# A four-layer Flamingo block: a new order of the work, and a second softmax that is not divided

## The chip, the cores and the metric

The kernel runs on one core of a Trainium2 chip. A core has five engines with one instruction queue each: TensorE (PE, with its weight loads PEld), VectorE (DVE), ScalarE (ACT), GpSimd (POOL) and SyncE (SP), which issues most transfers. Within a queue the order is the written one; between queues only semaphores order the work. The metric is the device time of one execution, in microseconds (us).

## The reference

The input x has 32 sequences of 64 rows of 128 columns, here 16 tiles of 128 rows. Four layers are added to x in turn, each on a LayerNorm of x and times the tanh of a gain.

```python
x = x + jnp.tanh(g_xattn[0]) * _L0_xattn_ref(ctx_1024, ctx_1024, _layernorm(x), mask, rel_bias)
x = x + jnp.tanh(g_ffn[0]) * _L0_ffn_ref(_layernorm(x), gate_w, expert_w)
x = x + jnp.tanh(g_xattn[1]) * _L1_xattn_ref(_layernorm(x), ctx_1024, ctx_1024, W1, b1, W2, b2, gamma, beta)
x = x + jnp.tanh(g_ffn[1]) * _L1_ffn_ref(_layernorm(x), w_gate, w_up, w_down)
```

The first is attention with 16 heads and softplus in place of the exponential, the second a mixture of eight experts with the best two, the third single-head attention followed by its own LayerNorm, a small two-layer network and another LayerNorm, and the fourth a gated feed-forward network whose operands are rounded to FP4 in blocks of 16. The change touches the third and the fourth most:

```python
att = jax.nn.softmax(scores, axis=-1)
V_att = jnp.einsum('bru,bud->brd', att, V)
X = layer_norm(Q + V_att)                      # gamma * (x - mu) / sqrt(var + 1e-6) + beta
ffn = jnp.maximum(X @ W1 + b1, 0.0) @ W2 + b2
return layer_norm(ffn + X)
...
scale = jnp.max(jnp.abs(xb), axis=-1, keepdims=True) / 6.0
scale = jnp.maximum(scale, jnp.float32(1e-12))
xn = xb / scale
idx = jnp.searchsorted(_MID, jnp.abs(xn))
q = _GRID[idx] * jnp.sign(xn) * scale
```

## The kernel before

The 16 tiles go through two passes. The first pass does layers one and two, the second layers three and four. Both are software pipelines written out by hand: each engine has one function step1(s) and one step2(s), and in step s it works on several tiles at different stages, tile s + n for a stage that lies n steps ahead. step2 runs 17 steps behind step1 (AHEAD), so that from step 9 to step 18 both passes are in work. Within a step every piece of work has a place between 0 and 2, given by a yield, and `woven` merges the two functions by these places, engine by engine. The places set only the order in each engine's queue; what an instruction waits for is a semaphore.

First pass, by tile: LayerNorm of x for the query (ScalarE, L477), its transpose (TensorE, L687), the copy into a block form (L513), scores in two halves (L635), bias (VectorE, L905), exponential and logarithm (ScalarE, L521, L525), w (VectorE, L984), values (TensorE, L643), the division by the sums and the sum into x (VectorE, L918 to L923, L1022), statistics and norm (VectorE L1031, L1040; GpSimd L325 to L333; ScalarE), the transpose, the experts' products in two groups of four (TensorE, L676 and L694), the choice of two experts (VectorE L966 to L978, GpSimd L359 to L374), four experts added by VectorE (L900) and four scaled by ScalarE (L496) and added by GpSimd (L379, L381, L355).

Second pass, by tile: statistics of x, norm, q2 (ScalarE, L557); its transpose and the scores; sm, the negated scores with their maximum (VectorE, L1135); pr, the exponentials with their sum (ScalarE, L585); their transpose; the product with the values; xr, that product divided by the sum plus q2 (VectorE, L1078 and L1109); statistics and norm of xr; xh (ScalarE, L591), its transpose, the two-layer network, z; statistics and norm of z; zh, zg, x2b and x3, the new x (ScalarE L596, GpSimd L434 to L444); statistics and norm of x3; v (ScalarE, L574); FP4 of v: block maxima, two clamped scales, reciprocal, scaling (VectorE, L840 to L856), absolute value (ScalarE, L607), two rounding steps (VectorE, L860, L865), the scale back (vq, GpSimd, L347); gate and up products, tanh, ha, hh; FP4 of hh in the same way (hq on GpSimd); the down product and the output.

Three of the norms of the second pass (of x, xr and z, of tiles t + 7, t + 4 and t + 3) are done together by GpSimd, in one round of four instructions on three columns: variance plus epsilon, negated mean, power of -0.5, product. The norms ahead of layers two and four are each done alone, by the same four instructions on one column. GpSimd works through the second pass in the order: norm of x3, round, hq, zg and x3, x2b, vq.

## Time and profile before

The heading figures come from three timed runs and one profiled execution.

| what | value |
|---|---|
| median of 3 runs | 254.04 us (253.76 to 254.65) |
| profiled execution | 256.75 us |
| its span, first to last instruction | 254.9 us |
| TensorE, matmul busy | 194.3 us, 76% |
| VectorE busy | 212.8 us, 83% |
| GpSimd busy | 177.6 us, 70% |
| ScalarE busy | 170.9 us, 67% |
| mean granted TensorE clock | 0.921 |

A row of the timeline is one instruction: its start, its duration, engine, line, operation, output from inputs, and in square brackets how long the engine had been idle before it and who ended that. A row of the groups gives the total busy time and the mean duration in ns of all instructions of a line and shape. In the chain of waits a row is a piece of work that the end of the run depended on. Durations of neighbours on an engine may overlap a little.

### The profile page before, as it was taken

How to read it: one execution, taken by the hardware profiler on the slowest of the kernel's cores; microseconds unless marked ns; L12 is line 12 of the kernel's file. 1: busy time of each engine (PE TensorE's matmuls, PEld its weight loads, DVE VectorE, ACT ScalarE, POOL GpSimd, SP SyncE). 2: the span in 40 equal slices, each digit the busy share in tenths (PEclk: the TensorE clock that was granted, in tenths of full speed). 3: DMA queues.
4: the chain of work that ended last, by engine and by line, in shares of the span. 5: the costliest groups of instructions: out<-in, count | busy, mean ns of one | idle time of the engine just before them, and what ended most of it. 6: DMA issues, size and time to landing. Idle time of an engine off the chain costs nothing.

```text
span 254.9 us, 4823 instructions
## 1 busy us (share of the span) xinstructions
PE 194.3 (76%) x987; PEld 142.6 (56%) x987; DVE 212.8 (83%) x855; ACT 170.9 (67%) x488; POOL 177.6 (70%) x451
## 2 busy tenths in 40 slices
PE   0795797699999898967596597777766777766583
PEld 0585674587778576645353265555555555544362
DVE  4388999977899999996648699999998999988760
ACT  6565467673988879765666867777777787764431
POOL 3207137763579777999989888888888889988411
PEclk9998789957999999999869959999999999988977
DMA  6999998200000000000000000000000000000000
GB/s 189 343 332 278 328 283 301 95 1 3 0 0 4 1 0 1 4 0 0 1 0 5 0 0 0 13 13 10 12 13 13 10 10 12 14 12 10 12 10 21
DMA packets 11148, 15.00 MB, mean 59 GB/s; under 512 B 1520, under 2 KB 6128, under 8 KB 10992
## 3 DMA queue, kind: packets, MB, share of 16 engines
q1 hardware_dynamic: 10688, 14.65, 17.8%
q8 instruction: 8, 0.13, 0.2%
q14 instruction: 20, 0.16, 0.2%
q10 hardware_dynamic: 432, 0.05, 0.1%
HBM read 13.65 MB, written 1.05 MB: 58 GB/s over the span
## 4 chain that ended last, share of the span: by engine, by line
POOL 34%; DVE 31%; issue 17%; PE 10%; ACT 6%; POOLq 1%; DMA 1%; DVEq 0%; ACTq 0%
POOL ln L329 11%; DVE y L905 5%; PE S L635 3%; POOL ln L326 3%; POOL ln L325 3%; DVE w L984 3%; POOL ln L333 2%; POOL hq L347 2%; DVE x_all L900 2%; DVE vn L856 2%; POOL psum L379 2%; DVE hs L840 2%; PE M L694 1%; POOL x2b L444 1%; DVE o_s L923 1%
## 5 line engine op out<-in xcount | busy, mean ns | idle before, releaser
L329 POOL TENSOR_TENSOR ln<-ln,neghalf 128x1 f32<-128x1 f32 (+1 forms) x52 | 43.3, 832 | 4.3
L643 PE MATMUL Y<-vblk,w 128*128 128x72 f32 x256 | 37.3, 295 | 3.4 <-DVE o_s L923 3.4
L643 PEld LDWEIGHTS Y<-vblk,w 128*128 128x128 f32 x256 | 35.4, 214 | 3.7 <-issue 3.7
L635 PE MATMUL S<-qexp,kexp 128*128 128x128 f32 (+1 forms) x128 | 33.6, 397 | 3.3 <-DVE y L905 2.0
L325 POOL TENSOR_TENSOR ln<-mv,eps 128x1 f32<-128x1 f32 (+1 forms) x52 | 14.8, 285 | 26.0 <-DVE mv L1040 22.2
L635 PEld LDWEIGHTS S<-qexp,kexp 128*128 128x128 f32 x128 | 26.3, 230 | 6.9 <-issue 4.1
L905 DVE SCALAR_TENSOR_TENSOR y<-S,kneg,rab 128x256 f32<-128x256 f32 x64 | 22.3, 410 | 3.3 <-PE S L635 2.8
L900 DVE SCALAR_TENSOR_TENSOR x_all<-M,wf,x_all 128x128 f32<-128x128 f32 x64 | 21.8, 341 | 3.5 <-PE M L676 1.5
L694 PE MATMUL M<-weT,xT 128*128 128x512 f32 x32 | 19.1, 682 | 7.3 <-ACT part L496 7.3
L513 ACT ACTIVATE qexp<-S 32x128 f32<-32x128 f32 x64 | 17.0, 265 | 3.8 <-PE S L687 3.3
L676 PE MATMUL M<-weT,xT 128*128 128x512 f32 x32 | 18.1, 650 | 1.8 <-DVE x_all L900 1.8
L789 PE MATMUL Y<-guT,xqT 128*128 128x352 f32 x32 | 15.8, 579 | 4.5 <-ACT xqT L563 4.3
L347 POOL TENSOR_TENSOR hq<-hn,hs 128x352 f32<-128x352 f32 x16 | 12.6, 786 | 8.3 <-DVE hn L865 8.3
L496 ACT ACTIVATE part<-M,wf 128x128 f32<-128x128 f32 x64 | 18.1, 365 | 0.2
L521 ACT ACTIVATE ex<-y 128x768 f32<-128x768 f32 x16 | 13.5, 843 | 6.6 <-DVE y L905 6.2
L462 ACT ACTIVATE xh<-xr,ln 128x128 f32<-128x128 f32 x16 | 7.9, 492 | 12.5 <-POOL ln L333 12.5
L462 ACT ACTIVATE xn<-x_all,ln 128x128 f32<-128x128 f32 x16 | 7.9, 491 | 11.2 <-POOL ln L333 11.2
L333 POOL TENSOR_TENSOR ln<-ln 128x1 f32<-128x1 f32 (+1 forms) x52 | 11.8, 227 | 4.1
L525 ACT ACTIVATE ex<-ex 128x768 f32<-128x768 f32 x16 | 13.5, 843 | 0.5
L803 PE MATMUL M<-downT,hqT 128*128 128x128 f32 x96 | 13.6, 278 | 0.0
L984 DVE SCALAR_TENSOR_TENSOR w<-ex,y 128x512 f32<-128x512 f32 x16 | 10.9, 684 | 3.0 <-ACT ex L525 2.9
L796 PE MATMUL M<-guT,xqT 128*128 128x352 f32 x32 | 13.4, 503 | 0.0
(158 smaller groups left out, 605.5 us busy)
## 6 DMA issues: line engine op xcount, KB each, us to landing
vblk<-in_values SPq DMA_DIRECT2D x16, 288.0 KB, 4.2
kexp<-in_keys SPq DMA_DIRECT2D x16, 256.0 KB, 4.1
kT_all<-in_ctxT SPq DMA_DIRECT2D x1, 1024.0 KB, 8.5
out_x<-out_s SPq DMA_DIRECT2D x16, 64.0 KB, 1.5
x_all<-in_x SPq DMA_DIRECT2D x1, 768.0 KB, 8.4
w<-in_ffn_w SPq DMA_DIRECT2D x1, 576.0 KB, 7.0
weT<-in_expertT SPq DMA_DIRECT2D x1, 512.0 KB, 6.5
x_all<-in_x SPq DMA_DIRECT2D x1, 192.0 KB, 4.5
```

The lines of the kernel that those rows point to most:

```text
L325: pool.tensor_tensor(ln[:, par, 0, rows], mv[:, par, rows, 1], eps[:, rows], ALU.add).then_inc(ve_s, 1)
L329: pool.tensor_tensor(ln[:, par, 1, rows], ln[:, par, 0, rows], neghalf[:, rows], ALU.pow).then_inc(rstd_s, 1)
L347: pool.tensor_tensor(dst.rearrange("p (b k) -> p b k", k=BLK), n.rearrange("p (b k) -> p b k", k=BLK), scale.unsqueeze(2).to_broadcast([P, ...
L496: last = act.activation(part[:, p, e - DVE_E, :], M1[:, (e - 4) * D:(e - 3) * D], ACT.Copy, scale=wf[:, p, e:e + 1])
L513: last = act.activation(qexp[GW * g:GW * g + GW, p, g, :], S[GW * g:GW * g + GW, 2, 0:P], ACT.Copy, scale=float(HD) ** -0.5)
L635: mm = pe.matmul(S[:, b, c0:c0 + G * n], kexp[:, t, 2 * b + half, :], qexp[:, p, :, SEQ * b + q0:SEQ * b + q0 + n], start=True, stop=True)
L643: mm = pe.matmul(Y[:, c], w[:, p, half, g, :], vblk[:, t, half, g, :], start=(half == 0), stop=(half == 1), skip_group_check=True)
L676: pe.matmul(M0[:, :], xT[:, p, :], weT[:, 0:4, :].rearrange("p e d -> p (e d)"), start=True, stop=True)\
L694: pe.matmul(M1[:, :], xT[:, p, :], weT[:, 4:8, :].rearrange("p e d -> p (e d)"), start=True, stop=True)\
L900: dve.scalar_tensor_tensor(out=x_all[:, t, :], in0=M0[:, e * D:(e + 1) * D], scalar=wf[:, p, e:e + 1], in1=x_all[:, t, :], op0=ALU.mult, o ...
L905: return dve.scalar_tensor_tensor(out=y[:, p, 2 * c0:2 * c0 + 2 * G * n].rearrange("p (g b q) -> p g b q", g=G, b=2)[:, :, b, :], in0=S[:, ...
L984: dve.scalar_tensor_tensor(out=w[:, p, 0].rearrange("p g c -> p (g c)"), in0=ex[:, p, 0:G * P], scalar=SP_CAP, in1=y[:, p, 0:G * P], op0=A ...
```

## The change

The second softmax is not divided. With the sum s of the exponentials, LayerNorm((values / s) + q2) with epsilon e is the same as LayerNorm(values + s x q2) with epsilon e x s x s. ScalarE multiplies q2 by s (q2s) and writes the scaled epsilon; TensorE adds q2s to the values in PSUM by a product with the identity matrix; the reciprocal and xr are gone, and the statistics and xh read the sum from PSUM. The transposed exponentials move from bank S to bank T.

The FP4 stages clamp the block maximum once, where they made two clamped scales; the factors 6 and 1/6 go into the scaling, which becomes a scalar_tensor_tensor, and into copies that ScalarE makes anyway.

The two single norms of GpSimd take the negated mean into the last instruction: variance, power, and one tensor_scalar with the power as scalar.

The order of every engine's work in both passes is new, and some stages change their step: the experts' products are issued a step later in TensorE's own count, the first query a step earlier in ScalarE's (ahead of the tanh of the gains and of the table load that follows it), x2 two steps earlier. In the first pass TensorE goes through a step as: first experts, scores first half, transposes, values, logits, values, scores second half, other experts. VectorE: statistics, expert, y of the first half, expert, maximum, expert, the sums, index, division, w, the sum into x, y of the second half, expert. The setup of the weights stays in its steps. The diff, cut to its core:

```diff
-        FIRST1, LAST1 = -5, TILES - 1 + 3
-        FIRST2, LAST2 = -8, TILES - 1 + 1
+        FIRST1, LAST1 = -6, TILES - 1 + 1
+        SETUP = -5
+        FIRST2, LAST2 = -8, TILES - 1 + 3
...
+            def row_norm(mv, ln, p, row, t, ve_s, rstd_s, nmr_s):
+                pool.tensor_tensor(ln[:, p, 0, row:row + 1], mv[:, p, row, 1:2], eps[:, row:row + 1], ALU.add)\
+                    .then_inc(sig[ve_s], 1)
+                pool.wait_ge(sig[ve_s], t + 1)
+                pool.tensor_tensor(ln[:, p, 1, row:row + 1], ln[:, p, 0, row:row + 1], neghalf[:, 0:1], ALU.pow)\
+                    .then_inc(sig[rstd_s], 1)
+                pool.wait_ge(sig[rstd_s], t + 1)
+                pool.tensor_scalar(ln[:, p, 3, row:row + 1], mv[:, p, row, 0:1], ln[:, p, 1, row:row + 1], -1.0, ALU.mult,
+                                   ALU.mult).then_inc(sig[nmr_s], 1)
...
             def step2(s):
-                yield 0.00
+                yield 0.19
+                for t, p in tile(s + 1):
+                    pool.wait_ge(sig["v_q"], t + 1)
+                    freed(pool, sig["xqT_ready"], t, 2)
+                    unscaled(vq[:, p, :], vn[:, p, :], vs[:, p, 1, :], sig["v_xq"])
+                yield 0.46
                 for t, p in tile(s + 2):
                     freed(pool, sig["v_ready"], t, 2)
                     pool.wait_ge(sig["mv3"], t + 1)
...
+                    row_norm(mv[1], ln[1], p, 0, t, "ve3", "rstd3", "nmr3")
+                yield 0.66
+                for t, p in tile(s + 3):
+                    if at(t, 0):
+                        pool.wait_ge(sig["gains_ready"], 2)
+                    freed(pool, sig["x3_ready"], t, 2)
+                    pool.tensor_tensor(x2b[:, p, :], x_all[:, t, :], tbeta[:], ALU.add).then_inc(sig["x2b_ready"], 1)
+                yield 0.67
                 if round_of(s) is not None:
...
+                    act.activation(q2s[:, p, :], q2[:, p, :], ACT.Copy, scale=soft[:, p, 1:2]).then_inc(sig["q2s_ready"], 1)
+                    if round_of(t - AHEAD_B) >= 2:
+                        act.wait_ge(sig["ve2"], 2 * (round_of(t - AHEAD_B) - 1))
+                    act.activation(epsR[:, (t - AHEAD_B) % 2, 2:3], soft[:, p, 1:2], ACT.Square, scale=1e-3).then_inc(sig["epsB_ready"], 1)
...
+                    pe.wait_ge(sig["q2s_ready"], t + 1)
+                    pe.wait_ge(sig["prT_saved"], t + 1)
+                    freed(pe, sig["xh_ready"], t, 1)
+                    pe.matmul(S[:, 2, 384:512], ident[:], q2s[:, p, :], start=True, stop=False)
+                    pe.matmul(S[:, 2, 384:512], prT[:, p, :], ctx_all[:, t, :], start=False, stop=True).then_inc(sig["vatt_ready"], 1)
...
                     def scales():
-                        dve.wait_ge(steps_s, 5 * t + 1)
-                        dve.tensor_scalar(s[:, 1, :], s[:, 0, :], -1 / (6 * f), -1e-12, ALU.mult, ALU.min)\
-                            .then_inc(steps_s, 1)
-                        dve.tensor_scalar(s[:, 2, :], s[:, 0, :], TIE / 6, 1e-12 * f * TIE, ALU.mult, ALU.max)\
-                            .then_inc(steps_s, 1)
+                        dve.wait_ge(steps_s, 4 * t + 1)
+                        dve.tensor_scalar(s[:, 1, :], s[:, 0, :], 6e-12 * f, None, ALU.max).then_inc(steps_s, 1)
...
                     def scaled():
-                        dve.wait_ge(steps_s, 5 * t + 4)
-                        dve.tensor_tensor(blocks(n), blocks(src), each(s[:, 3, :]), ALU.mult).then_inc(steps_s, 1)
+                        dve.wait_ge(steps_s, 4 * t + 3)
+                        dve.scalar_tensor_tensor(out=blocks(n), in0=blocks(src), scalar=6 / TIE, in1=each(s[:, 2, :]),
+                                                 op0=ALU.mult, op1=ALU.mult).then_inc(steps_s, 1)
...
-                    dve.scalar_tensor_tensor(out=xr[:, p, :], in0=S[:, 2, 384:512], scalar=soft[:, p, 2:3], in1=q2[:, p, :], op0=ALU.mult,
-                                             op1=ALU.add).then_inc(sig["xr_ready"], 1)
...
+                for t, p in tile(s + 4):
+                    row_stats(2, p, S[:, 2, 384:512], "vatt_ready", t, "statsB")
```

## Rows read from the trace of the kernel before

**Rows 1.** The page, busy us of each engine with its share of the span.

```profile
PE 194.3 (76%) x987; PEld 142.6 (56%) x987; DVE 212.8 (83%) x855; ACT 170.9 (67%) x488; POOL 177.6 (70%) x451
```

**Rows 2.** Stretches: length, busy us of PE, PEld, DVE, ACT, POOL, clock, DMA.

```profile
48.00:64.00 16.00, 14.60 (x57) 10.98 (x58) 12.01 (x50) 9.81 (x28) 9.65 (x26) 0.68 0.01 2
...
88.00:100.00 12.00, 11.15 (x67) 8.39 (x66) 11.55 (x46) 10.20 (x30) 8.82 (x25) 1.00 0.00 1
...
112.00:125.00 13.00, 8.65 (x48) 5.41 (x47) 9.16 (x42) 6.40 (x23) 11.98 (x33) 1.00 0.00 0
...
163.00:176.60 13.60, 9.99 (x58) 7.49 (x58) 13.27 (x57) 10.22 (x33) 11.14 (x27) 1.00 0.04 11
```

**Rows 3.** The chain that ended last: start us, us, what.

```profile
82.19 0.69 DVE w L984
...
94.09 0.69 DVE w L984
...
149.24 0.78 POOL ln L329
...
203.94 0.82 POOL ln L329
...
222.89 0.82 POOL ln L329
```

**Rows 4.** Timeline of one second-pass step: start us, us, engine, operation.

```profile
157.13 0.39 POOL L325 TENSOR_TENSOR ln<-mv,eps 128x3 f32<-128x3 f32 x1
...
158.91 0.79 POOL L347 TENSOR_TENSOR hq<-hn,hs 128x352 f32<-128x352 f32 x1
...
159.14 0.71 DVE L856 TENSOR_TENSOR vn<-v,vs 128x128 f32<-128x128 f32 x1
...
159.91 0.46 POOL L434 TENSOR_TENSOR zg<-zh,tgamma 128x128 f32<-128x128 f32 x1 [0.21 <-ACT zh L462]
...
160.86 0.46 POOL L444 TENSOR_TENSOR x2b<-x_all,tbeta 128x128 f32<-128x128 f32 x1
...
161.38 0.28 DVE L932 BATCH_NORM_STATS2 st<-x_all 128x6 f32<-128x128 f32 x1
...
161.54 0.40 POOL L347 TENSOR_TENSOR vq<-vn,vs 128x128 f32<-128x128 f32 x1 [0.23 <-DVE vn L865]
...
161.59 0.39 DVE L845 TENSOR_SCALAR hs<-hs 128x22 f32<-128x22 f32 x1
...
162.06 0.31 DVE L1109 SCALAR_TENSOR_TENSOR xr<-S,soft,q 128x128 f32<-128x128 f32 x1
...
162.28 0.19 POOL L325 TENSOR_TENSOR ln<-mv,eps 128x1 f32<-128x1 f32 x1 [0.34 <-DVE mv L1103]
...
163.90 0.39 POOL L325 TENSOR_TENSOR ln<-mv,eps 128x3 f32<-128x3 f32 x1
```

**Rows 5.** Groups by line: busy us, mean ns, idle before.

```profile
L1078 DVE RECIPROCAL soft<-soft 128x1 f32<-128x1 f32 x16 | 2.4, 152 | 0.0
...
L847 DVE TENSOR_SCALAR hs<-hs 128x22 f32<-128x22 f32 x16 | 2.7, 166 | 0.0
...
L932 DVE BATCH_NORM_STATS2 st<-S 128x6 f32<-128x128 f32 x16 | 4.6, 288 | 2.1 <-PE S L779 2.1
...
L374 POOL TENSOR_SCALAR wf<-u,top,tanh_g 128x8 f32<-128x8 f32 x16 | 5.9, 366 | 1.7
...
L333 POOL TENSOR_TENSOR ln<-ln 128x1 f32<-128x1 f32 (+1 forms) x52 | 11.8, 227 | 4.1
...
L496 ACT ACTIVATE part<-M,wf 128x128 f32<-128x128 f32 x64 | 18.1, 365 | 0.2
...
L470 ACT ACT_TABLE_LOAD x1 | 1.3, 1283 | 0.0
```

**Rows 6.** Timeline of the drain, VectorE, as Rows 4.

```profile
239.34 0.29 DVE L856 TENSOR_TENSOR vn<-v,vs 128x128 f32<-128x128 f32 x1
...
240.00 0.29 DVE L860 SCALAR_TENSOR_TENSOR vn<-vm,vn 128x128 f32<-128x128 f32 x1
```

More of the change, by code:

```diff
@@ new lines, in step2 @@
+                yield 0.14
+                for t, p in tile(s + 2):
+                    act.wait_ge(sig["nmr2"], round_of(t - AHEAD_C) + 1)
+                    freed(act, sig["zg_ready"], t, 2)
+                    normed(zh[:, p, :], S[:, (1, 3)[p], 0:D], ln[1], (t - AHEAD_C) % 2, 3, sig["zh_ready"])
+                yield 0.29
+                for t, p in tile(s + 1):
+                    act.wait_ge(sig["v_steps"], 4 * t + 4)
+                    freed(act, sig["v_q"], t, 2)
+                    act.activation(vm[:, p, :], vn[:, p, :], ACT.Abs, scale=ROUND).then_inc(sig["v_abs"], 1)
@@ L542, in step2 @@
+                yield 0.46
                 for t, p in tile(s + 5):
@@ L732, in step2 @@
                 yield 0.00
-                for t, p in tile(s + 3):
+                for t, p in tile(s + 2):
                     pe.wait_ge(sig["xh_ready"], t + 1)
@@ L767, in step2 @@
                     pe.matmul(S[:, (1, 3)[p], 0:D], xxT[:, p, :], ident[:], start=True, stop=False)
-                yield 0.33
-                for t, p in tile(s + 1):
+                yield 0.18
+                for t, p in tile(s):
                     pe.wait_ge(sig["v_xq"], t + 1)
@@ L973, in step1 @@
                     dve.max_index(idx[:, p, :], m8[:, p, :], logits).then_inc(sig["idx_ready"], 1)
+                yield 0.47
+                for t, p in tile(s + 2):
+                    dve.wait_ge(sig["den_ready"], t + 1)
+                    dve.reciprocal(den[:, p, 1], den[:, p, 0]).then_inc(sig["rden_ready"], 1)
+                yield 0.47
+                for t, p in tile(s):
                     dve.wait_ge(sig["idx_ready"], t + 1)
@@ L1126, in step2 @@
-                yield 0.63
-                for t, p in tile(s + 3):
-                    round_stats(3, t, p, "statsC", "mvC")
-                yield 0.78
-                for t, p in tile(s + 5):
+                for t, p in tile(s + 4):
                     if at(t, 0):
@@ new lines, in step2 @@
+                yield 0.60
+                for t, p in tile(s + 1):
+                    fp4_v(t, p).add()
+                yield 0.60
+                for t, p in tile(s):
+                    dve.wait_ge(sig["h_ready"], t + 1)
+                    fp4_h(t, p).largest()
+                yield 0.60
+                for t, p in tile(s + 1):
+                    fp4_v(t, p).take_off()
+                yield 0.60
+                for t, p in tile(s + 2):
+                    row_stats(0, p, x_all[:, t, :], "x3_ready", t, "statsD")
@@ new lines, in step2 @@
+                yield 0.65
+                for t, p in tile(s):
+                    freed(dve, sig["h_xq"], t, 2)
+                    fp4_h(t, p).scales()
+                yield 0.65
+                for t, p in tile(s + 2):
+                    dve.wait_ge(sig["statsD"], t + 1)
+                    freed(dve, sig["nmr3"], t, 2)
+                    dve.bn_aggr(mv[1][:, p, 0, :], st[1][:, p, 0, :]).then_inc(sig["mv3"], 1)
+                yield 0.68
+                for t, p in tile(s):
+                    fp4_h(t, p).inverse()
@@ new lines, in step2 @@
+                yield 0.68
+                for t, p in tile(s + 4):
+                    row_stats(2, p, S[:, 2, 384:512], "vatt_ready", t, "statsB")
+                yield 0.68
+                for t, p in tile(s):
+                    fp4_h(t, p).scaled()
+                yield 0.74
+                for t, p in tile(s + 3):
+                    row_stats(3, p, S[:, (1, 3)[p], 0:D], "z_ready", t, "statsC")
+                yield 0.85
+                for t, p in tile(s + 4):
+                    round_stats(2, t, p, "statsB", "mvB")
@@ L1166, in _ @@
+                yield 0.99
+                for t, p in tile(s + 3):
+                    round_stats(3, t, p, "statsC", "mvC")
             both_passes(step1, step2)
```

597 lines of the change are left out of this document (266 added, 331 removed).

## The prediction, made before the change was run

> **What bounds the kernel now.** I read the page's busy shares first. VectorE is the busiest engine at 83%, GpSimd and TensorE follow at 70% and 76% [rows 1], so no engine fills the span and the stages have to be taken apart. The table of stretches does that [rows 2]. At 88 to 100 us, in the first pass, VectorE works 11.55 of 12.00 us and TensorE 11.15. At 112 to 125, where the passes overlap, GpSimd works 11.98 of 13.00 and VectorE only 9.16. At 163 to 176.6, in the second pass, VectorE works 13.27 of 13.60 and GpSimd 11.14. At 48 to 64 TensorE was granted 0.68 of its clock, a mix of its levels of 1.2 and 2.4 GHz, and worked 14.60 of 16.00 us.
>
> The chain of waits gives the length of a step. In the first pass w at 82.19 and 94.09 are two steps apart: 5.95 us each. In the second pass the power of x3's norm runs from 149.24 to 203.94 in eight steps, 6.84 each (stretch A), and on to 222.89 in three, 6.32 each (stretch B) [rows 3].
>
> The timeline of one step of stretch A shows what closes the loop [rows 4]. GpSimd's round norm starts at 157.13 and the next at 163.90, 6.77 later. Between them lie the round norm (1.78 to hq's start), hq 0.79, zg with x3 0.95 (159.91 to 160.86), x2b 0.46, vq 0.40 and the norm of x3 1.62 (162.28 to 163.90): 6.00 of work. The rest, 0.77, is waits: 0.21 for ScalarE's zh, 0.23 for VectorE's vn, 0.34 for VectorE's mv. VectorE is all but full meanwhile, so stretch A goes at VectorE's pace, with GpSimd 0.8 behind it.
>
> **The change part by part.** *VectorE's removals.* Per tile of the second pass go xr (0.31 [rows 4]), the reciprocal of the softmax sum (0.152) and one clamp in each of the two FP4 stages (0.166 for h; v's are as short) [rows 5]. Neighbours on VectorE overlap: the statistics at 161.38 last 0.28 and the next starts after 0.21 [rows 4]. So each removal frees its duration less some 0.08: 0.23 + 0.07 + 0.09 + 0.09 = 0.48 us a step. The statistics of the sum now read PSUM: 288 ns for the row from PSUM [rows 5], 0.28 for one from SBUF [rows 4], so nothing. The scaling becomes a scalar_tensor_tensor with the same two inputs; alone on the machine the old form and a scalar_tensor_tensor of the same size both take 0.29 [rows 6], so nothing. VectorE's step falls from 6.77 to 6.77 - 0.48 = 6.3, and to 6.1 if its idle time (13.60 - 13.27, so 0.17 in each of two steps [rows 2]) goes too.
>
> *GpSimd's fused shift.* Two of three norms per tile lose the negated mean and end in one tensor_scalar with a per-partition scalar. No such row exists at this size. The plain shift takes 227 ns; the one tensor_scalar with pointer scalars, wf, 366 [rows 5]. The dropped instruction lay mostly in the time in which the power waits for the variance, so I credit 0.15 and charge between 0 and 0.14: a gain of 0.0 to 0.15 a norm, taken as 0.1 since the new operand is one column wide, like the shift's.
>
> *GpSimd's new order.* x2b moves from between x3 and vq to behind the norm of x3, and vq to ahead of it. The path x3, its statistics, the two mv steps, norm cannot be shortened by an order: now the statistics start at 161.38 and the norm at 162.28, 0.90 later [rows 4]; one clamp less makes 0.82, and some 0.05 lies between x3's end and the statistics. In that 0.87 GpSimd now has vq, 0.40, alone, and idles 0.47; before it had x2b as well. So its loop is 6.00 - 0.10 + 0.47 = 6.37 if the other two waits close, 6.9 if zh's 0.21 and the 0.34 stay in another form, and 5.9 if the path shortens to vq's length. I take 6.35, just above VectorE's 6.1 to 6.3. What is late next is the same norm: v, and all of VectorE's work on it, queues behind it.
>
> *Sum for the second pass.* Stretch A: 8 x (6.84 - 6.35) = 3.9 us less. Stretch B, already on GpSimd's loop at 6.32: nothing.
>
> *ScalarE and TensorE.* ScalarE gets the copy q2 times the sum (at most 365 ns by the copy with a per-partition scale [rows 5]) and a square of one column, less than that: under 0.7 us a step. It worked 10.22 of 13.60 in stretch A [rows 2], 5.1 of 6.8, so its cover is 1.7 now and 0.6 at 6.35. Beyond that it would be the bound. TensorE gets one more 128-column product; it worked 9.99 of 13.60 [rows 2]: hidden. New waits: the sum in PSUM frees its place only when xh has read it (before, when xr had), so TensorE's product for the next tile waits for xh, with hid, z and the score product queued behind it and VectorE's statistics waiting for those. xh comes early in ScalarE's step, right behind the round norm, and the next round norm is 5 us off (158.91 to 163.90 [rows 4]): nothing, and one ScalarE operation of 0.37 a step if ScalarE is late. The round norm also waits for the scaled epsilon, made a step earlier: nothing.
>
> *First pass.* Its work is the same; only the order moves. On TensorE the first four experts' product now comes behind the second half of the scores and the other experts' product, and the first half of the next scores directly behind it. VectorE's y on these scores stands behind four short instructions (expert, statistics, mv, expert: under 1 us), about what the four score products take. Between 0 and 0.3 us a step could be waited; I take 0.07 in ten steps, nearest to none, because TensorE has 0.85 us of 12.00 free [rows 2]: +0.7.
>
> *Overlap.* GpSimd paces it. vq leaves one of its steps (0.40) and some six norms give 0.1 each: -1.0; by the same rows it could be 0 to -2.
>
> *Start and end.* The first tile's q stands ahead of tanh and of a table load, 1.28 us [rows 5], that now lies in the chain to the first scores. VectorE's statistics of the rest of x follow anyway; between 0 and 0.9, taken as 0.3. The drain of the last tile loses one clamp in each of two stages: -0.2. No load or store moves on SP's queue.
>
> Sum: -3.9 - 1.0 + 0.7 + 0.3 - 0.2 = about -4.0. The profiled execution took 256.75 (span 254.9, 1.85 around it), 2.7 above the median of 254.04, so it becomes 252.7 and the median 250.0.
>
> *A collision weighed.* vn's scaling takes 0.71 at 159.14, inside GpSimd's hq of 158.91 to 159.70 [rows 4], and 0.29 at 239.34 where GpSimd is idle [rows 6]. The clamp at 161.59 takes 0.39 inside vq, 0.22 above its like. The sum above leaves these collisions as they are.
>
> The Trainium skill, "Advanced Engine Details and Errata", section GPSIMD Details, says that the two engines share a read and a write interface and conflict when the VectorE instruction has two SBUF inputs. By that rule the whole-width FP4 steps, the x2 and x3 sums and the scalings exclude each other, and any new order only moves the collisions; the trace agrees in both places named. A result of its own follows from it, the third rival.
>
> **The rivals.** (1) *The wait closes.* If the scaling and the clamp no longer collide (0.42 + 0.22 less), VectorE needs 5.5, the path from x3 to the norm shortens, and GpSimd's 5.9 sets the step: 8 x 0.94 + 3 x 0.42 = 8.8 instead of 3.9, 245.1 us. For it: both collisions are with GpSimd operations that move. Against: hq and vq stay next to the same VectorE work.
>
> (2) *The norm behind x3 eats the gain: slower.* GpSimd's loop at its upper end, 6.9: 8 x 0.06 + 3 x 0.58 = 2.2 us more in the second pass in place of 3.9 less, 250.0 + 6.1 = 256.1. The place is the wait between x3 and its norm, the price 0.55 a step above my value, and it decides from a step of 6.70 on, the mean of the eleven before. For it: the filler x2b is taken out of that wait. Against: with both fillers GpSimd waited 0.34 there all the same [rows 4], so VectorE, which gets shorter, was the late one.
>
> (3) *One collision more.* A VectorE instruction that now runs alone falls beside a GpSimd one, 0.42 a step by vn's two rows, on the loop: 11 x 0.42 = 4.6, 254.6: no change. This is the rule's own outcome.
>
> (4) *TensorE's clock.* In 48 to 64 VectorE got 12.01 us of work done in 16.00, where 88 to 100 does 11.55 in 12.00 [rows 2]: 3.5 us lost. If the new order avoids that stretch, 246.5; if it meets one more, 253.5.
>
> That the change doesn't do what it says can only be for the fused shift; this is its 0.0.
>
> **How the numbers follow.** Forecast, 247 to 253: 0.45. Rival 1: 0.19. Rival 2: 0.18. Rival 3: 0.10. Rival 4: 0.04 each way. 0.3% is 0.76 us, about what a measurement of this kernel can tell from no change, so the same is 253.3 to 254.8. Faster: 0.45 + 0.19 + 0.04 = 0.68; same: 0.10 + 0.04 = 0.14; slower: 0.18. The likeliest gives 250.0. The range reaches below rival 1 and to the foot of rival 2, 243.5 to 255.8.
>
> **What would show it.** Right: steps of 6.2 to 6.5 between the powers of x3's norm in the second pass; GpSimd idle about half a us ahead of each, for VectorE's mv; ScalarE under 6 us a step; first-pass steps of 5.95 to 6.1; GpSimd full in the overlap. Wrong: a second-pass step over 6.7 or under 6.0; a first-pass step over 6.3 with TensorE at full clock; VectorE waiting for TensorE's sum; a longer chain up to the first w than the 0.9 us allowed.

## The result, and the profile after

The changed kernel takes 244.11 us (243.24 to 244.87, four runs); the kernel before, run beside it, 254.34 (253.76 to 255.51). The ratio is 0.960 (95% interval 0.956 to 0.965): 10.2 us less, where 4.0 were forecast. In a later comparison (number 13 below) it was 246.69 against 254.70, ratio 0.972 (0.962 to 0.982): 8.0 us less. So a difference of 3 us between two changed kernels is read from their traces below and not from their ratios. The time lies inside the range given, at its low end, and near the first rival's 245.1; the sum was wrong in its size. Where some executions of a kernel took over 1.5% more than its fastest, the ratios leave them out and the medians do not.

The profiled execution took 243.24 us, with a span of 241.4. The page's busy times and granted clock (in tenths of full speed, 40 slices), for [rows 1]:

```profile
PE 193.0 (80%) x1019; PEld 141.7 (59%) x1019; DVE 200.1 (83%) x790; ACT 175.4 (73%) x520; POOL 170.2 (70%) x422
...
PEclk9998595999999999997999579999999999997997
```

VectorE lost 12.7 us of work and still has the same share of a shorter span. Three stretches, for [rows 2] (length, busy us of PE, PEld, DVE, ACT, POOL, clock, DMA): first pass, overlap, second pass.

```profile
68.00:108.00 40.00, 37.38 (x215) 27.65 (x213) 38.12 (x161) 32.53 (x89) 33.87 (x85) 1.00 0.01 2
108.00:140.00 32.00, 24.00 (x99) 15.36 (x99) 18.71 (x92) 23.62 (x82) 28.80 (x77) 0.84 0.00 1
...
177.00:202.00 25.00, 21.03 (x127) 15.29 (x126) 22.99 (x93) 21.11 (x74) 21.84 (x49) 1.00 0.04 12
```

In the second pass VectorE works 92% of the time and GpSimd 87%: no engine is full. For a table by stage I take the starts of two VectorE instructions from each trace, w (one per tile in the first pass) and hh_ (one per tile in the second). The third line is number 12 below, the kernel before with a third buffer of q2; its first pass and second-pass order are those of the kernel before.

```
                       first w  w0-w8  w8-w15  w15-hh0  hh0-hh15  rest   span   second-pass step
before, profiled       13.19    56.96  42.20   33.74    98.89     9.92   254.9  6.78, some 6.32 to 7.73
after, profiled        13.56    53.66  40.46   31.84    91.82    10.06   241.4  6.19
before, q2 in three    13.29    53.27  42.18   33.59   100.36    10.11   252.8  6.78
```

The first line holds a step of 9.85 us between w6 and w7 that the third has not (5.83). It lies in the low-clock stretch of [rows 2], 48 to 64 us, where the third line's trace was granted 1.00; no other trace of this first pass has it. Against the third line the gain is 1.3 us in the first pass, 1.8 in the overlap and 8.5 in the second pass. The overlap is the least certain of the three: a second trace of the changed kernel (number 13) took 32.74 there, so its gain is 0.9 to 1.8.

What a step of the second pass waits for is in the chain of waits of the changed kernel (start us, us, what; one round of the loop, from round norm to round norm, takes two steps):

```profile
175.57 0.89 POOL ln L334
...
177.12 0.30 ACT vm L563
177.42 0.36 ACT xh L470
177.82 0.34 PE S L772
178.18 0.47 ACT xxT L575
178.69 0.49 PE S L787 x2
179.18 0.33 PE M L795 x3
...
179.84 0.33 PE S L817 x2
...
180.41 0.15 DVE mv L957
...
180.95 0.46 DVE hn L879
...
182.63 0.52 DVE ha L1131
...
183.77 0.45 DVE vn L879
...
184.98 0.15 DVE hs L866
...
185.21 0.19 DVE mv L1162
...
185.81 0.75 POOL ln L345
...
188.07 0.89 POOL ln L334
```

The reader sees a loop through four engines: the round norm, ScalarE's vm and xh, TensorE's transpose, xxT, hid and z, then z's statistics on VectorE, through VectorE's queue to the statistics of x3 (mv) and x3's norm, and back to the round norm. GpSimd's vq, from 184.93 to 185.39, ends together with that mv. In the kernel before the chain was another, and closed within one step: x3's norm, v, the scaling of v (0.71), hh_, hs, x3's statistics, x3's norm:

```profile
156.02 0.78 POOL ln L329
...
157.10 0.50 ACT v L462
...
159.14 0.71 DVE vn L856
159.85 0.43 DVE hh_ L1074
160.46 0.51 DVE hs L840
...
161.38 0.28 DVE st L932
...
162.75 0.82 POOL ln L329
```

Mean durations in the second pass, 150 to 195 us (busy us, mean ns, idle before), GpSimd's fused shift and VectorE's three steps on v:

```profile
L348 POOL TENSOR_SCALAR ln<-mv,ln 128x1 f32<-128x1 f32 x7 | 1.9, 268 | 0.7
...
L879 DVE SCALAR_TENSOR_TENSOR vn<-vm,vn 128x128 f32<-128x128 f32 x7 | 3.8, 544 | 0.0
...
L874 DVE SCALAR_TENSOR_TENSOR vn<-v,vs 128x128 f32<-128x128 f32 x8 | 2.3, 285 | 0.0
...
L884 DVE SCALAR_TENSOR_TENSOR vn<-vm,vn 128x128 f32<-128x128 f32 x7 | 1.9, 276 | 0.0
```

The scaling of v, 0.71 in a collision before [rows 4], now takes 0.285, as it did alone [rows 6]; the addition took the collision over at 0.544. Two more went: the clamp of h takes 0.155 (0.39 inside vq before [rows 4]), and the last step on v 0.276 (0.485 on average before, in 150 to 195 us). One came on GpSimd: the round norm's variance takes 0.476, 0.39 before [rows 4].

### The profile page after: what moved, and what is told of

Read it like the earlier page. It is cut to its first block, busy times and chain, and to the rows that moved or that the text cites. A ratio compares the mean times of both kernels' runs of the same rounds, so it can differ in the third digit from the quotient of the medians.

```text
span 241.4 us, 4844 instructions
## 1 busy us (share of the span) xinstructions
PE 193.0 (80%) x1019; PEld 141.7 (59%) x1019; DVE 200.1 (83%) x790; ACT 175.4 (73%) x520; POOL 170.2 (70%) x422
## 4 chain that ended last, share of the span: by engine, by line
POOL 26%; DVE 21%; PE 21%; issue 17%; ACT 11%; POOLq 1%; DMA 1%; ACTq 0%; DVEq 0%
POOL ln L334 6%; PE Y L661 4%; PE S L653 3%; DVE y L924 3%; PE S L787 2%; POOL ln L330 2%; ACT xxT L575 2%; POOL ln L345 2%; DVE x_all L919 2%; POOL top L374 2%; ACT xh L470 2%; PE S L772 2%; PE S L817 2%; PE M L718 2%; PE M L795 2%
## 5 line engine op out<-in xcount | busy, mean ns | idle before, releaser
L661 PEld LDWEIGHTS Y<-vblk,w 128*128 128x128 f32 x256 | 33.4, 205 | 5.2 <-DVE w L1044 5.0
L653 PE MATMUL S<-qexp,kexp 128*128 128x128 f32 (+1 forms) x128 | 31.2, 375 | 5.9 <-ACT qexp L487 4.9
L924 DVE SCALAR_TENSOR_TENSOR y<-S,kneg,rab 128x256 f32<-128x256 f32 x64 | 23.6, 412 | 4.9 <-PE S L653 4.5
L345 POOL TENSOR_TENSOR ln<-ln,neghalf 128x1 f32<-128x1 f32 x32 | 20.4, 637 | 2.5
L334 POOL TENSOR_TENSOR ln<-ln,neghalf 128x3 f32<-128x3 f32 x20 | 17.7, 885 | 1.7
L718 PE MATMUL M<-weT,xT 128*128 128x512 f32 x32 | 18.2, 654 | 0.0
L673 PE MATMUL M<-weT,xT 128*128 128x512 f32 x32 | 17.4, 627 | 0.7 <-DVE x_all L919 0.6
L342 POOL TENSOR_TENSOR ln<-mv,eps 128x1 f32<-128x1 f32 x32 | 6.1, 191 | 16.1 <-DVE mv L985 15.5
L951 DVE BATCH_NORM_STATS2 st<-S 128x6 f32<-128x128 f32 x32 | 8.8, 274 | 10.2 <-PE S L817 8.3
L470 ACT ACTIVATE zh<-S,ln 128x128 f32<-128x128 f32 x16 | 7.3, 458 | 7.9 <-POOL ln L338 7.8
L772 PE MATMUL S<-ident,xh 128*128 128x128 f32 x16 | 5.4, 337 | 9.1 <-ACT xh L470 9.1
```

The costliest lines, as they stand in the source:

```text
L334: pool.tensor_tensor(ln[:, par, 1, rows], ln[:, par, 0, rows], neghalf[:, rows], ALU.pow).then_inc(rstd_s, 1)
L345: pool.tensor_tensor(ln[:, p, 1, row:row + 1], ln[:, p, 0, row:row + 1], neghalf[:, 0:1], ALU.pow)\
L653: mm = pe.matmul(S[:, b, c0:c0 + G * n], kexp[:, t, 2 * b + half, :], qexp[:, p, :, SEQ * b + q0:SEQ * b + q0 + n], start=True, stop=True)
L661: mm = pe.matmul(Y[:, c], w[:, p, half, g, :], vblk[:, t, half, g, :], start=(half == 0), stop=(half == 1), skip_group_check=True)
L673: pe.matmul(M0[:, :], xT[:, p, :], weT[:, 0:4, :].rearrange("p e d -> p (e d)"), start=True, stop=True)\
L718: pe.matmul(M1[:, :], xT[:, p, :], weT[:, 4:8, :].rearrange("p e d -> p (e d)"), start=True, stop=True)\
```

## The experiments

Ratios are to the kernel before, run beside each on the same chip; "step" is the second pass's, from one hh_ to the next.

**1. The order alone.** The changed kernel with reciprocal and xr, both clamps and the four-instruction norms of the kernel before put back.

```diff
+                    dve.reciprocal(soft[:, p, 2:3], soft[:, p, 1:2]).then_inc(sig["rr_ready"], 1)
...
+                    dve.scalar_tensor_tensor(out=xr[:, p, :], in0=S[:, 2, 384:512], scalar=soft[:, p, 2:3], in1=q2[:, p, :], op0=ALU.mult,
...
-                    row_norm(mv[1], ln[1], p, 0, t, "ve3", "rstd3", "nmr3")
+                    variances(mv[1], ln[1], p, slice(0, 1), sig["ve3"])
```

> The new order of all engines alone; the divided softmax (reciprocal, xr), the two clamps and the four-instruction norms of the kernel before are put back into it. Theory A (GpSimd's loop sets the second pass after the change, and the fused shift is worth about 0.27 us a norm, not 0.1): the step between two hh_ in the second pass is 6.19 + 0.27 = 6.46, VectorE's work (about 5.7 + 0.5) still fits in it; over 15 steps 4 us more than the changed kernel's 244.1, with six norms of the overlap 249 to 250. The first pass keeps the changed kernel's 5.8 a step and has no step of 9.85. Rival B (VectorE sets the second pass, the order's gain is the collisions that it takes away): VectorE needs 5.7 + 0.5 = 6.2 without the collisions, so the step stays near 6.2 and the time is 244 to 246. Rival C (the removed instructions bring the second pass's gain, the order none): steps of 6.7 to 6.8 as before, 253.

260.65 us, ratio 1.024 (1.017 to 1.031), step 7.19. The first pass keeps the changed kernel's pace (w8 to w15 40.79). None of the three theories holds: the order alone is slower than the kernel before. In its waits ScalarE stands 0.9 us a step ahead of q2, for xr; numbers 5, 6 and 9 take that up.

**2. The removals alone.** The kernel before with undivided softmax, single clamp and fused norms; the transposed exponentials go to bank T as in the change.

```diff
-                    pe.transpose(S[:, 2, 256:384], pr[:, p, :], ident[:]).then_inc(sig["prT_ready"], 1)
+                    pe.transpose(T[:, 256:384], pr[:, p, :], ident[:]).then_inc(sig["prT_ready"], 1)
...
+                    act.activation(q2s[:, p, :], q2[:, p, :], ACT.Copy, scale=soft[:, p, 1:2]).then_inc(sig["q2s_ready"], 1)
```

> The removals alone in the old order: undivided softmax, one clamp, the single norms in three instructions; the first pass and its slow step stay as they were. Theory A: second-pass steps fall from 6.78 to 6.2 to 6.4, 15 of them, and the overlap by one us: 254.3 - 6 = 248 to 250. Rival B (the collisions, which stay in the old order, hold VectorE): steps of 6.5 to 6.7, 251 to 253. Rival C as Theory A, but with nothing left over for the order in the second pass: 6.2 a step.

261.18 us, ratio 1.023 (1.014 to 1.032), steps of 6.7 to 8.5: slower too. The waits of 150 to 192 us name the reason (us in total, times, longest):

```profile
PE T L749 <- ACT prT L627: 11.8, 6, 2.3
```

TensorE's transpose of the next q2 goes into bank T and stands behind ScalarE's copy of the exponentials. That is how I placed them in the old order, so this run doesn't price the removals; number 8 does.

**3. TensorE kept busy around the weights' setup.**

```diff
+                if WEIGHTS + 2 <= s <= WEIGHTS + 4:
+                    for _ in range(6):
+                        pe.transpose(T[:, 0:P], ident[:], ident[:])
```

> The kernel before with 11 idle transposes of the identity (128 columns each) on TensorE in three steps of the first pass, ahead of the experts' products, so that TensorE is not idle around the setup of the weights; they go to a bank nobody reads yet. Clock theory: the granted clock stays at 2.4 GHz through 50 to 61 us, the step of 9.85 us becomes one of about 6, and the time falls by 3.3 to 3.9, to 250.4 to 251. Rival (the setup of the weights itself costs that step, whatever the clock): the step stays, 254 to 255, or grows by the transposes, 0.1 to 0.2 each.

255.15 us, ratio 0.999 (0.994 to 1.005). The step from w6 to w7 is 5.84 and the granted clock in 48 to 64 us is 1.00, but that says nothing of the transposes: in five other runs with the old first pass and without them, w5 to w8 took 17.5 to 17.7 us too. The clock theory's 3.5 us weren't in the median. Why the clock fell in that one execution stays open.

**4. Four-instruction norms in the changed kernel.** The row_norm lines of number 1 alone.

> The changed kernel with the four-instruction norm of the kernel before in the two single norms; all else changed. Theory A (GpSimd's loop sets the step): 6.19 + 0.27 = 6.46 in the second pass, 4 us in 15 steps and one to two in the overlap, 249 to 250. Rival B (VectorE or the path through ScalarE and TensorE sets it, GpSimd has 0.3 of wait to give): 6.2, 244 to 245. The sum of the prediction (0.1 a norm) would have 6.29 and 246.

247.69 us, ratio 0.973 (0.966 to 0.980), step 6.39: +0.20 a step for 0.1 in the forecast. The overlap keeps 31.80. The ratio alone would not tell this run from the changed kernel in its later comparison; the step does.

**5. The divided softmax in the changed kernel**, with two buffers of q2, and **6. with three.**

```diff
-        q2 = sb("q2", [P, 2, D])
+        q2 = sb("q2", [P, 3, D])
...
-                    freed(act, sig["xr_ready"], t, 2)
+                    freed(act, sig["xr_ready"], t, 3)
```

> The changed kernel with the divided softmax of the kernel before put back: VectorE has the reciprocal and xr again (0.15 and 0.31 us a tile), ScalarE and TensorE lose q2s, the epsilon and the added product; q2's buffer comes free when VectorE has made xr, as before. Theory A (GpSimd's loop sets the step of 6.19 and VectorE has 0.5 of room): 6.2 to 6.3, 244 to 246. Rival B (VectorE's length): 6.19 + 0.3 = 6.5, 249. Rival D (the late release of q2: in the run with the new order alone ScalarE waited 0.9 a step for xr ahead of q2, with xh, hid and v queued behind it): 6.7 to 7.1, 252 to 258.

> As the run with the divided softmax put back, but with three buffers of q2 in place of two, so that q2 does not wait for xr. Rival D: the step falls back to 6.2 to 6.4, 244 to 247, and the difference of the two runs is the price of q2's release. If VectorE's instructions themselves cost (rival B): 6.5, the same as with two buffers, 249.

With two: 255.81 us, ratio 1.002 (0.997 to 1.007), steps of 6.9 to 7.4, the last five shorter. With three: 244.82, ratio 0.962 (0.950 to 0.974), 6.19, like the changed kernel. So reciprocal and xr, 0.46 us of VectorE a step, cost nothing where they stand in place of ScalarE's q2s and TensorE's added product; the late release of q2's buffer costs 11 us. A third buffer gives in this order all that the undivided softmax gives. The wait with two buffers (150 to 192 us):

```profile
ACT q L470 <- DVE xr L1162: 4.4, 6, 0.9
```

**7. Two clamps in the changed kernel.**

```diff
-                        dve.tensor_scalar(s[:, 1, :], s[:, 0, :], 6e-12 * f, None, ALU.max).then_inc(steps_s, 1)
+                        dve.tensor_scalar(s[:, 1, :], s[:, 0, :], -1 / (6 * f), -1e-12, ALU.mult, ALU.min)\
+                            .then_inc(steps_s, 1)
+                        dve.tensor_scalar(s[:, 2, :], s[:, 0, :], TIE / 6, 1e-12 * f * TIE, ALU.mult, ALU.max)\
+                            .then_inc(steps_s, 1)
```

> The changed kernel with the two clamps in each FP4 stage of the kernel before (0.16 us each in the trace of the changed kernel). Theory A (VectorE has room): steps of 6.2 to 6.25, 244 to 245. Rival B (VectorE's length, less what neighbours overlap): 6.19 + 0.18 = 6.37, 247. Rival E (the clamp of v lies in the loop from the norm through v, its scaling and its rounding to vq and the next norm, the clamp of h in the stretch behind x3's statistics, which is in the loop as well): both count in full, 6.19 + 0.32 = 6.5, 249.

251.09 us, ratio 0.987 (0.977 to 0.996), step 6.58: +0.39 for two instructions of 0.16, and 2.3 us in the overlap. One step of this run's timeline, VectorE and GpSimd (start, us, engine, operation):

```profile
182.86 0.46 POOL L362 TENSOR_TENSOR vq<-vn,vs 128x128 f32<-128x128 f32 x1 [0.32 <-DVE vn L886]
...
182.91 0.15 DVE L866 TENSOR_SCALAR hs<-hs 128x22 f32<-128x22 f32 x1
182.98 0.38 DVE L868 TENSOR_SCALAR hs<-hs 128x22 f32<-128x22 f32 x1
...
184.99 0.52 DVE L881 SCALAR_TENSOR_TENSOR hn<-hm,hn 128x352 f32<-128x352 f32 x1
185.00 0.82 POOL L428 TENSOR_TENSOR x2b<-x_all,tbeta 128x128 f32<-128x128 f32 x1
```

The second clamp runs into vq (0.38, ended with it), and x2b now starts with hn's addition and takes 0.82 for 0.46, in every step from 150 to 195 us (mean 0.821). The price is theory E's, both clamps in full, with rival 3's mechanism, a collision more, in the same run; the two shares aren't told apart.

**8. The removals alone, the exponentials left in bank S** (number 2 without its first two diff lines).

> The removals alone in the old order, as in the run before this one, but with the transposed exponentials left in bank S: there TensorE waited 2.2 us a step for ScalarE's copy of them, because the transpose of the next q2 into the same bank T stood behind it. Theory F (that wait was all that made the removals alone slow): steps of 6.2 to 6.4, 248 to 250. Rival G (the old order has no place for ScalarE's two new operations, they delay the copy and the sum, and VectorE waits for vm): steps stay at 6.8 to 7.2, 254 to 261.

252.07 us, ratio 0.990 (0.986 to 0.995), step 6.63. Theory F is half right: the wait is gone, but 0.15 a step is all that the removals bring in the old order, where the second pass keeps its collisions (scaling of v 0.527, clamp of h 0.386).

**9. The order alone, q2 in three buffers** (numbers 1 and 6 together).

> The new order alone, as in the first such run (divided softmax, two clamps, four-instruction norms), but with three buffers of q2, so that q2 does not wait for xr. Additive theory: the three removals are worth the same together as one by one, 0.20 (norms), 0.39 (clamps) and 0 (division with q2 freed) a step: 6.19 + 0.59 = 6.78, as long as the kernel before, and 244.1 + 3.6 + 7.0 + 0.7 = 255.4. Rival (the loops share slack, and VectorE is the longer one once all its work is back): steps of 6.4 to 6.6, 248 to 252. If q2's release was not the price of the first such run: 7.2, 260.

Three runs at 254.3 to 254.6 us and one at 250.45, too far apart for a ratio; the kernel before took 254.96 beside them. In the trace, of the run at 254.63, the step is 6.69, at a granted clock of 1.00 from 150 to 195 us. Its chain is the old kind, x3's norm, v, the FP4 steps, x3's statistics. Its scaling of v takes 0.285 as in the changed kernel, while its second clamp of h takes 0.416 and x2b 0.761: taking the one collision away is not enough. The additive theory said 6.78 and 255.4. Now the four corners stand:

```
second-pass step        old order   new order
all work                6.78        6.69
after the removals      6.63        6.19
```

The removals are worth 0.15 or 0.50, the order 0.09 or 0.44: by these traces most of the gain belongs to neither alone. The corner of 6.69 has three buffers of q2; with two it is 7.19 (number 1), and the order alone loses. The run at 250.45 has no trace: if its 4 us lay in these steps alone, its step would be 6.4 and little would be left that belongs to both. Against that, the step did not move with the time where there are several traces: 6.78, 6.78 and 6.77 in the old order at 254.6 to 257.2 us, 6.19 twice in the changed kernel at 243.2 and 245.6.

**10. Neighbours on VectorE that depend on each other.** The changed kernel, with index, comparison, sums, reciprocal and products of the first pass one behind the other, as they stood before.

```diff
-                yield 0.47
-                for t, p in tile(s + 2):
-                    dve.wait_ge(sig["den_ready"], t + 1)
-                    dve.reciprocal(den[:, p, 1], den[:, p, 0]).then_inc(sig["rden_ready"], 1)
...
+                yield 0.47
+                for t, p in tile(s + 2):
+                    dve.wait_ge(sig["den_ready"], t + 1)
+                    dve.reciprocal(den[:, p, 1], den[:, p, 0]).then_inc(sig["rden_ready"], 1)
```

> The changed kernel, with five of VectorE's instructions in the first pass in another order: the index of the maximum, its comparison, then the sums, their reciprocal and the division's products side by side, as they stood in the kernel before; the changed kernel has them interleaved, so that no instruction follows the one whose result it reads. Theory H (an instruction that reads the result of the one just before it starts 0.04 us after that one's end, where independent neighbours overlap by 0.06 to 0.08 us; the interleaving is the first pass's gain): three such pairs more, 0.1 us each, 5.70 becomes 5.9 to 6.0 a step at 70 to 108 us, and the time 2 to 3.5 us longer, 246 to 247.5. Rival I (the gain of the first pass is the collision of the sum into x, 365 to 280 ns, and TensorE's order): 5.7 to 5.8 a step, 244 to 245.

249.81 us, ratio 0.982 (0.979 to 0.985), with the very same instructions: 5.7 us over the changed kernel's first median, 3.1 over its median on this run's chip (number 13). In the traces the first pass, w0 to w15, is 4.8 longer. The timeline of this run, and then that of the changed kernel:

```profile
87.03 0.17 DVE L1012 FIND_INDEX8 idx<-m,S 128x8 uint32<-128x8 f32 x1
87.23 0.17 DVE L1019 TENSOR_TENSOR eq<-iota,idx 128x16 f32<-128x16 f32 x1
87.32 0.35 DVE L937 TENSOR_SCALAR den<-Y 64x16 f32<-64x16 f32 x2
87.71 0.26 DVE L1029 RECIPROCAL den<-den 128x16 f32<-128x16 f32 x1
88.00 0.73 DVE L942 SCALAR_TENSOR_TENSOR o_s<-Y,gq,den 64x128 f32<-64x128 f32 x2
```

```profile
89.17 0.35 DVE L937 TENSOR_SCALAR den<-Y 64x16 f32<-64x16 f32 x2
...
89.56 0.17 DVE L1017 FIND_INDEX8 idx<-m,S 128x8 uint32<-128x8 f32 x1
89.65 0.23 DVE L1021 RECIPROCAL den<-den 128x16 f32<-128x16 f32 x1
89.80 0.14 DVE L1028 TENSOR_TENSOR eq<-iota,idx 128x16 f32<-128x16 f32 x1
89.92 0.73 DVE L942 SCALAR_TENSOR_TENSOR o_s<-Y,gq,den 64x128 f32<-64x128 f32 x2
```

In the first fence eq, reciprocal and o_s each start 0.03 to 0.04 after the instruction that they read has ended; in the second the reciprocal and eq start 0.08 before their neighbour's end (o_s still starts 0.04 after the reciprocal). From w8 to w15 a step takes 6.10 against 5.78. One of these seven steps also holds a collision, the sum into x at 83.25 with 0.82 for 0.28; without its 0.54 the difference is 0.24 a step. That is theory H's price, and rival I, the collision of that sum, has the rest. From w0 to w8 the run is 2.6 longer, partly at a granted clock of 0.91 (50 to 68 us, 1.00 in the changed kernel), so I don't price a step there. The rows show the gaps; that no other effect of the new places is in the 0.24 was not tried.

**11. xh first on ScalarE** (xh, zh, vm in place of zh, vm, xh).

> The changed kernel with xh as ScalarE's first operation behind the round norm, ahead of zh and vm (now it is behind both). Theory K (the step of 6.19 is the loop round norm, vm, xh, its transpose, xxT, hid's and z's products, z's statistics, round norm, in which no engine is full): the loop loses about 0.65 us; GpSimd's work of 5.45 and VectorE's of 5.7 a step come next with their own waits, so steps of 5.8 to 6.0, 3 to 5 us less over 15 steps, 239 to 241. Theory A (GpSimd's loop through x3, its statistics and vq, 6.2): no change, or longer because zh and with it zg come 0.35 later: 244 to 246.

247.92 us, ratio 0.974 (0.969 to 0.979), steps of 6.1 to 6.9. Theory K is wrong in what follows: xh came earlier, and vm, now last, kept VectorE waiting 0.4 in most steps (DVE vn behind ACT vm in the waits).

**12. The kernel before, q2 in three buffers** (number 6's diff).

> The kernel before with three buffers of q2 in place of two. ScalarE waited 0.8 a step there for xr ahead of q2 as well. If that wait lies in the loop that sets the old order's step (as it does in the new order): steps of 6.78 fall to 6.0 to 6.3, 245 to 249. If the old order's step is the loop x3's norm, v, the scaling of v (0.71, in a collision), hh_, the statistics of x3 (as the chain of waits has it), in which q2 is not: no change, 253.5 to 255.5.

254.45 us, ratio 0.999 (0.995 to 1.002), step 6.78. The same wait as in number 5, in the kernel before (146 to 193 us), is worth nothing here:

```profile
ACT q L462 <- DVE xr L1109: 5.5, 7, 1.1
```

**13 to 16. The changed kernel again, and three orders of its loop**: vm, zh, xh (ScalarE); vm, xh, zh; and the first with hq's transposes behind z's product on TensorE.

```diff
+                yield 0.10
+                for t, p in tile(s + 1):
+                    act.wait_ge(sig["v_steps"], 4 * t + 4)
+                    freed(act, sig["v_q"], t, 2)
+                    act.activation(vm[:, p, :], vn[:, p, :], ACT.Abs, scale=ROUND).then_inc(sig["v_abs"], 1)
                 yield 0.14
                 for t, p in tile(s + 2):
                     act.wait_ge(sig["nmr2"], round_of(t - AHEAD_C) + 1)
```

> The changed kernel once more, beside the next three on one chip, for their comparison: 243 to 245, steps of 6.19 in the second pass. If low-clock stretches move from execution to execution, the one of 35 to 50 us of its first profile may lie elsewhere and the second pass may differ by up to 2 us; if they belong to the kernel, both stay.

> The changed kernel with ScalarE's vm ahead of zh and xh behind it (vm needs nothing of the round norm, for which ScalarE is idle 0.53 just before zh). Loop theory (the step of 6.19 is the round norm, zh, vm, xh, transpose, xxT, hid, z, statistics, and VectorE waits 0.36 a step for z): xh comes 0.2 earlier and nothing later, steps of 5.95 to 6.05, 2 to 3.5 us less than the changed kernel. If the step is GpSimd's own loop through x3, its statistics and vq: 6.15 to 6.2, no change.

> As the run before, and xh ahead of zh too: vm, xh, zh. Loop theory: xh 0.55 earlier, but zh 0.35 later, and with it zg, x3 and x3's statistics 0.2; the round loop would allow 5.65, the loop over x3 asks for 6.2 to 6.4: between 6.1 and 6.4, worse than vm, zh, xh. With xh, zh, vm it was 6.4, where the late vm kept VectorE waiting 0.4 a step.

> As vm, zh, xh, and on TensorE the three transposes of hq (0.33) behind the product that ends z, no longer ahead of it. The round loop loses another 0.0 to 0.33 (ScalarE's hid, 0.37, lies in the same stretch): steps of 5.8 to 6.05, if no other loop ends it; VectorE's work of 5.7 is the floor. 239.5 to 242.

246.69 (step 6.19 again), 244.50 (243.23 to 246.54; 6.18), 248.86 (6.6) and 252.74 us (6.83). The first order moves nothing: VectorE no longer waits for z, but vm, now ahead of zh and xh, waits for VectorE and they for it, in a loop of the same length:

```profile
ACT vm L558 <- DVE vn L874: 2.1, 7, 0.3
```

With hq's transposes late, ScalarE's hqT and what stands behind it in its queue is late instead. I read this as several loops of about the same length at 6.19, not one; no run isolates them. None of the three is shown faster than the changed kernel.

**17, 18. The fused norm in the old order**: taken out of number 8, and alone in the kernel before.

> The old order with the undivided softmax and the single clamp, as in the second run of the removals, but with the four-instruction norms. There the fused shift took 0.64 us, where it takes 0.27 in the changed kernel, since it began 0.07 before VectorE's hn took the bus of both (hn's addition, two inputs in SBUF, 0.52), and the norm of x3, 1.85 from its start to its end, lies in the loop. Collision theory: the four instructions take 1.60 as in the kernel before, the step falls from 6.63 to 6.4, and the longer norm makes the kernel faster: 248 to 250. If the shift's length has another reason or its loop has no part in the step: 6.6 to 6.8, 252 to 254.

> The kernel before with the fused norms alone, all else as it was. Collision theory: the shift of x3's norm meets hn's addition here too (in the kernel before the old shift ends 0.12 after that addition begins) and takes 0.6; the dropped negation saves 0.2; the step becomes 6.78 + 0.2 to 0.25 = 7.0, slower by 3 us, 257. If the fused shift saves what it saves in the new order (0.20 a step): 6.58, 251.

Number 17: 253.50 us, ratio 0.989 (0.979 to 0.999), step 6.61. Number 18: 254.40 us, ratio 1.003 (0.999 to 1.007), most steps 7.0. Two rows each of number 8 and of number 17, GpSimd and VectorE:

```profile
178.55 0.64 POOL L347 TENSOR_SCALAR ln<-mv,ln 128x1 f32<-128x1 f32 x1
...
178.62 0.52 DVE L879 SCALAR_TENSOR_TENSOR hn<-hm,hn 128x352 f32<-128x352 f32 x1
```

```profile
179.49 0.59 POOL L330 TENSOR_SCALAR ln<-mv 128x1 f32<-128x1 f32 x1
...
179.50 0.50 DVE L872 SCALAR_TENSOR_TENSOR hn<-hh_,hs 128x352 f32<-128x352 f32 x1
```

In number 8 the shift takes 0.64 beside hn's addition (0.27 in the changed kernel); with four instructions the negated mean takes 0.59 beside hn's scaling (0.23 for three columns a little later in the same run). From its first instruction to its end x3's norm lasts 1.8 either way: the saved instruction is lost in whichever collision comes. In number 18 the shift itself is short (0.26); there the round norm's variance and power take 0.55 and 1.03 beside hn's two steps, where the kernel before had 0.39 [rows 4] for the variance. The step of 7.0 is as forecast, by another instruction; 0.8 less in the overlap and 0.7 in the first pass make up for it.

## Why the prediction was wrong in its size

The step that failed is the sum for the second pass, -3.9 where the traces show -7.1 to -8.5, and under it the reading that VectorE's pace set stretch A and GpSimd's loop stretch B. The length of a step came close, 6.19 for 6.35; the number of steps that it counts for did not.

*What bounds the kernel.* VectorE's pace was read from busy shares and one timeline. The chain of waits of the kernel before, followed through one step, shows a loop in which VectorE's queue, GpSimd's norm and ScalarE's v alternate. Number 12 and number 6 show how little a wait or an engine's work tells by itself.

*VectorE's removals, 0.48 a step.* Mis-sized one by one. In the new order reciprocal and xr, credited with 0.30, are worth 0 (number 6), and the two clamps, credited with 0.18, are worth 0.39 (number 7), with the collisions that they bring.

*The fused shift, 0.1 a norm.* It is worth 0.20 a step in the new order (number 4) and nothing inside a collision (17). The upper bound of 0.15 was too low: the charge against the fusion came from wf's row of 0.366 [rows 5], and the shift takes 0.27 in the second pass. One more credit was missed altogether: undividing frees q2's buffer without VectorE, and in the new order that wait alone would cost 0.8 a step (number 5).

*GpSimd's loop, 6.35.* Measured 6.19 through the whole pass. The gap between x3's end and its norm is there, about as foreseen: 184.61 to 185.54, 0.93, with vq's 0.46 in it. But GpSimd waits there for VectorE's vn ahead of vq (2.2 us in seven steps), and hardly for mv (0.2).

*Sum for the second pass, -3.9.* It is -7.1 between the two profiled executions, -8.5 against number 12. Stretch B was no stretch of its own: in number 12 the old step is 6.78 for eleven steps, nearly to the end. So 14 or 15 steps count, not 8, and each is 0.59 shorter, not 0.49. Of the 4.6 us missing some 3.1 are the count and 1.4 the length. The signs of being wrong that the prediction names for this step, over 6.7 or under 6.0, didn't come up: they ask for a step's length and not for how many steps it holds.

*"The sum leaves the collisions as they are."* They moved: 0.43 off the scaling of v, 0.23 off the clamp of h and 0.21 off the last step on v, 0.25 on its addition; and with two clamps in the new order 0.36 on x2b. What rival 1 said of the scaling and the clamp came true. Its time nearly did too, but by luck: VectorE works 5.7 a step, not 5.5, and a step takes 6.19, not 5.9, while 14 or 15 steps count and not its eleven, and the overlap and the first pass gained beside it.

*First pass, +0.7.* Wrong in sign: -1.3 against number 12. I weighed TensorE's new order and costed VectorE's at nothing; number 10 prices it at some 0.24 a step. The first step is 1.55 longer (7.28 for 5.73) and eats part of it; why wasn't tried.

*Overlap, -1.0.* Measured -0.9 to -1.8. Of its two reasons GpSimd's shorter norms fail: with the long norms it is 31.80. With two clamps it is 34.11, which points at VectorE; what vq's move brought was not tried.

*Start +0.3, drain -0.2.* The start is +0.3 to +0.4, the drain within 0.2 of nothing. ScalarE works 5.2 us a step, under the 6 allowed; the extra product and q2s are hidden, as forecast.

*Rivals.* 4: the low clock was real in the trace and not in the median, so its 3.5 belonged to the 2.7 by which the profiled execution lay above the median, not among the rivals. 3: one collision more happened in number 7, at 0.36 on x2b and 0.23 on the clamp. 2 didn't happen. The rule that the prediction quotes speaks of VectorE instructions with two inputs in SBUF; of the two places it names, that fits the scaling, while the clamp has one.

## What to carry to other kernels

Where no engine is full, price an edit by the closed loop of waits it lies on, and look for the next loop of nearly the same length. Work off the loop cost nothing here (number 6), and removals worth 1% and an order worth little or less than nothing by itself were worth 3 to 4% together. When an edit drops the last reader of a buffer, price the release as well: one run with a third buffer told that the release, not the work, was the gain. Before a price is read from one stretch of one trace, ask how long it lasts and whether another trace has it. On VectorE, put something independent between an instruction and the one that reads it (number 10).

## What the runs showed of the hardware

In the two timelines of number 10 VectorE starts an independent instruction about 0.08 us before the last one ends and one that reads its neighbour's result 0.03 to 0.04 after; the same instructions in another order cost 3.1 to 5.7 us of 244. The Trainium skill, "VectorE: DVE Perf Modes", section "Rules for kernel authors", advises to minimize the number of operations and not their semaphores, since the pipeline is flushed in any case. Number 10 doesn't bear that out as the whole price: with the count unchanged, the order of neighbours cost some 0.24 us a step.

The same GpSimd instruction takes 0.46 or 0.82 (x2b), 0.27 or 0.64 (the fused shift), 0.23 or 0.59 (the negated mean of one column), by what VectorE runs at that moment, and VectorE's clamp of 22 columns 0.15 or 0.38. The Trainium skill, "SBUF — State Buffer", section "Who interferes with whom", says that whoever comes first holds the shared ports for a whole instruction and the other is blocked. Number 7 agrees in the main: x2b, 0.46 long by itself, ends 0.31 after hn's addition, and the clamp ends with vq. The start times of a trace don't tell who came first, though: the shift of number 8 started 0.07 before hn's addition, and it was the one that took longer.
